# Attention scores in 32-row by 64-column TensorE tiles, with two-head masks and unpadded q and k

**Profiler page.** The page is one execution under the profiler, slowest core; times in us unless marked ns, Lnnn a source line. Parts: engine busy times, 40 slices in busy tenths (PEclk is TensorE's granted clock), DMA queues, the critical chain, the costliest instruction groups (busy, mean ns, idle before and its releaser), DMA issues.

```text
span 2152.9 us, 54779 instructions
## 1 busy us (share of the span) xinstructions
PE 1962.0 (91%) x19222; PEld 1533.1 (71%) x19318; DVE 1927.6 (90%) x3965; ACT 1859.2 (86%) x3851; POOL 1455.8 (68%) x1159
## 2 busy tenths in 40 slices
PE   5699999999999999999999999999999999999997
PEld 2477777777777777777777777777777777777776
DVE  5899999999999999999999999999999999999982
ACT  4898889898888898988989898889888888898982
POOL 2667767667676676676766767677767676676772
PEclk7899999999999999999999999999999999999999
DMA  2033333333323232323233323233333333333323
GB/s 84 22 80 81 84 79 83 79 83 79 83 79 83 75 87 73 89 72 86 76 84 78 85 77 83 78 80 82 79 78 82 80 80 82 80 82 80 83 73 100
DMA packets 99794, 171.33 MB, mean 80 GB/s; under 512 B 56003, under 2 KB 56454, under 8 KB 99622
## 3 DMA queue, kind: packets, MB, share of 16 engines
q1 hardware_dynamic: 99750, 170.76, 30.8%
HBM read 31.59 MB, written 28.31 MB: 28 GB/s over the span
## 4 chain that ended last, share of the span: by engine, by line
PE 56%; DVE 25%; issue 11%; ACT 4%; DMA 1%; SPq 1%; POOL 0%; DVEq 0%; POOLq 0%; ACTq 0%
PE psum L803 22%; PE psum L833 9%; DVE q_win L635 4%; PE psum L946 4%; PE psum L953 3%; PE psum L838 3%; DVE k_win_l L630 3%; DVE q_l L617 3%; PE psum L822 3%; DVE v_l L624 2%; DVE v_l L623 2%; DVE y L649 2%; PE psum L963 2%; DVE x_l L609 2%; DVE leaky L569 2%
## 5 line engine op out<-in xcount | busy, mean ns | idle before, releaser
L717 POOL TENSOR_TENSOR x<-x,leaky 96x384 f32<-96x384 f32 x192 | 192.5, 1002 | 383.3 <-DVE leaky L569 383.3
L803 PE MATMUL psum<-y_a,w_a 128*96 128x384 f32 x1728 | 397.4, 358 | 3.3 <-DMA y_a<-y_low 3.3
L734 POOL TENSOR_TENSOR p_l<-e_sb,p_h 128x512 f16<-128x512 f32 x288 | 379.2, 1343 | 13.5 <-ACT p_h L424 13.5
L741 POOL TENSOR_TENSOR q_head_l<-q_l,consts 128x1536 f16<-128x1536 f16 x96 | 298.0, 3104 | 124.5 <-DVE q_l L617 124.5
L752 POOL TENSOR_TENSOR max_diag<-row_max,consts 128x512 bf16<-128x512 f32 x288 | 292.7, 1044 | 110.7 <-DVE row_max L660 110.7
L803 PE MATMUL psum<-y_b,w_b 128*96 128x384 f32 x1728 | 359.3, 343 | 1.3 <-DMA y_c<-y_low 1.3
L803 PEld LDWEIGHTS psum<-y_b,w_b 128*96 128x96 f32 x1728 | 279.7, 162 | 28.4 <-DMA y_c<-y_low 2.3
L803 PEld LDWEIGHTS psum<-y_a,w_a 128*96 128x96 f32 x1728 | 269.4, 166 | 25.2 <-DMA y_a<-y_low 4.0
L410 ACT ACTIVATE e_sb<-psum 128x512 f32<-128x512 f32 x288 | 172.1, 599 | 111.6 <-PE psum L833 111.6
L575 DVE RECIPROCAL r_sum<-p_sum 128x384 f32<-128x384 f32 x96 | 244.1, 2542 | 0.2
L417 ACT ACTIVATE xn_t<-psum,shift,rstd 128x96 f32<-128x96 f32 x576 | 206.9, 436 | 11.7 <-POOL shift L766 4.8
(11 more groups left out here) (125 smaller groups left out, 5648.9 us busy)
## 6 DMA issues: line engine op xcount, KB each, us to landing
y_b<-y_a SPq DMA_DIRECT2D x96, 367.5 KB, 3.3
x_in<-in_x SPq DMA_DIRECT2D x96, 288.0 KB, 3.0
out<-x SPq DMA_DIRECT2D x96, 288.0 KB, 2.5
y_a<-y_low SPq DMA_DIRECT2D x96, 122.5 KB, 2.3
y_b<-y_low SPq DMA_DIRECT2D x96, 122.5 KB, 2.3
y_c<-y_low SPq DMA_DIRECT2D x96, 122.5 KB, 2.3
y_c<-y_low SPq DMA_DIRECT2D x96, 122.4 KB, 2.3
y_c<-y_low SPq DMA_DIRECT2D x96, 122.2 KB, 2.3
```

Of the source, the lines that this page charges most:

```text
L717: return nc.gpsimd.tensor_tensor(x2_e[:, cols], x2_e[:, cols], leaky[:, cols], ALU.add)
L734: last = nc.gpsimd.tensor_tensor(p_l[:, 2 * j:2 * j + 2, :], e_sb[:, 2 * j:2 * j + 2, :], p_h[:, 2 * j:2 * j + 2, :], ALU.subtract)
L741: nc.gpsimd.tensor_tensor(q_head_l[:, :, :].rearrange("p b (h n) -> p b h n", h=NH), q_l[:, :, :].unsqueeze(2).broadcast_to([128, NB, NH, N]),
L803: mm = nc.tensor.matmul(bank(BK_CONV2[j], slice(0, C), slice(0, HALF)), weights, rhs, start=(m == 0), stop=(m == PER_HALF - 1))
```

**Old kernel.**

| what | before |
|---|---|
| time, median of 3 runs (range) | 2153.88 us (2153.53 to 2154.38) |
| the profiled execution: span | 2152.9 us |
| TensorE products, busy | 1962.0 us (91%) |
| VectorE, busy | 1927.6 us (90%) |
| ScalarE, busy | 1859.2 us (86%) |
| GpSimd, busy | 1455.8 us (68%) |
| q_win copies on VectorE, mean of each of the two | 944 ns, 258 ns |
| k_head on VectorE, 128x1536, mean | 958 ns |
| k_win_h copies on ScalarE, mean of each of the two | 508 ns, 521 ns |
| q_head_h on ScalarE, mean of each of the four | 604 ns |
| q_head_l on GpSimd, 128x1536, mean | 3104 ns |
| in the chain of waits: one bias or maximum product of 512 columns | 0.22 us |
| in the chain: six 256-column score products | 0.66 us |
| first scores, from their first product to the transposes after them | 1007.25 to 1008.59 us |

**Computes.**

```python
xw = x.reshape(B, Cc, nh, WS, nw, WS).transpose(0, 2, 4, 3, 5, 1).reshape(-1, N, Cc)   # 8x8 patches, N = 64
...
qkv = xn @ qkv_w.T + qkv_b          # xn: layer norm over C = 96
q, k, v = (heads(q), heads(k), heads(v))                                  # 4 heads of 16
scores = jnp.einsum('bhnd,bhmd->bhnm', q, k) / jnp.sqrt(jnp.float32(QD)) + bias
attn = jax.nn.softmax(scores, axis=-1)
o = jnp.einsum('bhnm,bhmd->bhnd', attn, v)
...
x = x + o                           # after the output projection
y = conv 1x1 to 2C; y = a * sigmoid(b); y = conv 3x3 (edge padding); leaky relu
return x + y
```

**Change tried.** Each score product now covers one patch and two heads: 32 rows of q or k by 64 output columns, with 128 moving columns. The masks hold two heads in place of four, q and k are not padded, and the two patches of a block and its two pairs of heads go to four different parts of the array. `place` and `STAGES` lay the results out so that the two head pairs write to different banks in each stage, and the bank shared between the pairs is entered only after a semaphore. The exponential, the split of its result and attention times v follow the new layout. The first bank of S and of ST is complete after two of the three stages.

```diff
-    headmask = ((p[:, None] // QD) % NH == np.arange(NH * N)[None] // N).astype(np.float16)
-    head = ((p[:, None] // QD) % NH == np.arange(NH)[None]).astype(np.float32)
+    headmask = ((p[:, None] // QD) % 2 == np.arange(2 * N)[None] // N).astype(np.float16)
+    head = ((p[:, None] // QD) % 2 == np.arange(2)[None]).astype(np.float32)
...
         k_h = sb("k_h", [128, NB, N], F16)
-        q_win = sb("q_win", [128, NB, 128], F16)
-        k_win_h = sb("k_win_h", [128, NB, 128], F16)
-        k_win_l = sb("k_win_l", [128, NB, 128], F16)
-        k_head = sb("k_head", [128, NB, NH * N], F16)
-        q_head_h = sb("q_head_h", [128, NB, NH * N], F16)
-        q_head_l = sb("q_head_l", [128, NB, NH * N], F16)
+        k_l = sb("k_l", [128, NB, N], F16)
+        k_head = sb("k_head", [128, NB, 2 * N], F16)
+        q_head_h = sb("q_head_h", [128, NB, 2 * N], F16)
+        q_head_l = sb("q_head_l", [128, NB, 2 * N], F16)
         row_max = sb("row_max", [128, NB * NH], F32)
...
+        def place(b, head):
+            pair, h = head // 2, head % 2
+            if b >= 4:
+                return 0, 4 * pair + 2 * (b - 4) + h
+            return (2, 1)[pair], 2 * b + h
+        STAGES = (((4, 5), (0, 1)), ((0, 1), (4, 5)), ((2, 3), (2, 3)))
         def BK_C1(phase):
...
                     act.wait_ge(st_done[j], g + 1)
-                    nc.scalar.activation(e_sb[:, 2 * j:2 * j + 2, :].rearrange("p a n -> p (a n)"),
+                    nc.scalar.activation(e_sb[:, j, :],
                                          bank(BK_ST(phase)[j], slice(0, 128), slice(0, 512)), ACT.Exp,
...
-                    act.wait_ge(k_h_done, f + 1)
                     wait_if(act, f - 1, st_done[2], f)
-                    nc.scalar.activation(k_win_h[0:64, :, 0:N], k_h[0:64], ACT.Copy)
-                    nc.scalar.activation(k_win_h[64:128, :, N:2 * N], k_h[64:128], ACT.Copy).then_inc(k_win_done, 1)
                     act.wait_ge(q_h_done, f + 1)
-                    for n in range(NH):
+                    for n in range(2):
                         last = nc.scalar.activation(q_head_h[:, :, N * n:N * n + N], q_h[:, :, :], ACT.Copy, scale=is_head[:, n:n + 1])
                     last.then_inc(q_head_h_done, 1)
-            act.wait_ge(pads_set, 1)
             iterations(act, body)
...
                         r = slice(64 * w, 64 * w + 64)
-                        last = nc.vector.tensor_tensor(by_half(k_win_l[r, :, N * w:N * w + N]), qk_cols(phase, slice(64, 128), w),
+                        last = nc.vector.tensor_tensor(by_half(k_l[r]), qk_cols(phase, slice(64, 128), w),
                                                        by_half(k_h[r]), ALU.subtract)
                     last.then_inc(k_l_done, 1)
                     wait_if(dve, f - 1, s_done[2], f)
-                    nc.vector.tensor_copy(q_win[0:64, :, 0:N], q_h[0:64])
-                    nc.vector.tensor_copy(q_win[64:128, :, N:2 * N], q_h[64:128]).then_inc(q_win_done, 1)
-                    mask = headmask[:, :].rearrange("p (h n) -> p h n", h=NH).unsqueeze(1).broadcast_to([128, NB, NH, N])
-                    nc.vector.tensor_tensor(k_head[:, :, :].rearrange("p b (h n) -> p b h n", h=NH),
-                                            k_h[:, :, :].unsqueeze(2).broadcast_to([128, NB, NH, N]), mask,
+                    mask = headmask[:, :].rearrange("p (h n) -> p h n", h=2).unsqueeze(1).broadcast_to([128, NB, 2, N])
+                    nc.vector.tensor_tensor(k_head[:, :, :].rearrange("p b (h n) -> p b h n", h=2),
+                                            k_h[:, :, :].unsqueeze(2).broadcast_to([128, NB, 2, N]), mask,
                                             ALU.mult).then_inc(k_head_done, 1)
...
                         pool.wait_ge(p_h_done[j], g + 1)
-                        last = nc.gpsimd.tensor_tensor(p_l[:, 2 * j:2 * j + 2, :], e_sb[:, 2 * j:2 * j + 2, :],
-                                                       p_h[:, 2 * j:2 * j + 2, :], ALU.subtract)
+                        last = nc.gpsimd.tensor_tensor(p_l[:, j, :], e_sb[:, j, :], p_h[:, j, :], ALU.subtract)
                     last.then_inc(p_l_done, 1)
                 if there(f):
                     pool.wait_ge(q_l_done, f + 1)
                     wait_if(pool, f - 1, st_done[2], f)
-                    nc.gpsimd.tensor_tensor(q_head_l[:, :, :].rearrange("p b (h n) -> p b h n", h=NH),
-                                            q_l[:, :, :].unsqueeze(2).broadcast_to([128, NB, NH, N]),
-                                            headmask[:, :].rearrange("p (h n) -> p h n", h=NH).unsqueeze(1).broadcast_to([128, NB, NH, N]),
+                    nc.gpsimd.tensor_tensor(q_head_l[:, :, :].rearrange("p b (h n) -> p b h n", h=2),
+                                            q_l[:, :, :].unsqueeze(2).broadcast_to([128, NB, 2, N]),
+                                            headmask[:, :].rearrange("p (h n) -> p h n", h=2).unsqueeze(1).broadcast_to([128, NB, 2, N]),
                                             ALU.mult).then_inc(q_head_l_done, 1)
...
+                def tiles(banks, terms, stage):
+                    last = [None, None]
+                    for step in range(2):
+                        for t, (stationary, moving) in enumerate(terms):
+                            for w in range(2):
+                                for pair in range(2):
+                                    b = STAGES[stage][pair][step]
+                                    j, at = place(b, 2 * pair)
+                                    r = 64 * w + 32 * pair
+                                    last[pair] = nc.tensor.matmul(
+                                        bank(banks[j], slice(64 * w, 64 * w + 64), slice(N * at, N * at + 2 * N)),
+                                        stationary[r:r + 32, b, :], moving[r:r + 32, b, :], start=False,
+                                        stop=(t == len(terms) - 1 and step == 1 and (stage == 2 or stage + pair == 2)))
+                    return last
                 def transpose_back(k):
...
-                    for j in range(3):
+                    def bias_and_max(j):
                         pe.wait_ge(diag_done[j], g + 1)
-                        def block_scores(k, q, stop=False):
-                            for n in range(2):
-                                mm = nc.tensor.matmul(bank(BK_ST(phase)[j], slice(0, 128), slice(256 * n, 256 * n + 256)),
-                                                      k[:, 2 * j + n, :], q[:, 2 * j + n, :], start=False, stop=stop and n == 1)
-                            return mm
                         both = bank(BK_ST(phase)[j], slice(0, 128), slice(0, 512))
                         nc.tensor.matmul(both, bias[:, :], twice(scaled_pos), start=True, stop=False)
-                        nc.tensor.matmul(both, negwin[:, :], max_diag[:, 2 * NH * j:2 * NH * j + 2 * NH, :].rearrange("p h n -> p (h n)"),
+                        nc.tensor.matmul(both, negwin[:, :], max_diag[:, 8 * j:8 * j + 8, :].rearrange("p h n -> p (h n)"),
                                          start=False, stop=False)
-                        if j == 0:
-                            pe.wait_ge(q_head_h_done, g + 1)
-                            pe.wait_ge(q_head_l_done, g + 1)
-                            pe.wait_ge(k_l_done, g + 1)
-                            pe.wait_ge(k_win_done, g + 1)
-                        block_scores(k_win_h, q_head_h)
-                        block_scores(k_win_l, q_head_h)
-                        block_scores(k_win_h, q_head_l, stop=True).then_inc(st_done[j], 1)
+                    terms = ((k_h, q_head_h), (k_l, q_head_h), (k_h, q_head_l))
+                    bias_and_max(0)
+                    bias_and_max(1)
+                    pe.wait_ge(q_head_h_done, g + 1)
+                    pe.wait_ge(q_head_l_done, g + 1)
+                    pe.wait_ge(k_l_done, g + 1)
+                    tiles(BK_ST(phase), terms, 0)[0].then_inc(st_mixed, 1)
+                    bias_and_max(2)
+                    pe.wait_ge(st_mixed, g + 1)
+                    tiles(BK_ST(phase), terms, 1)[1].then_inc(st_done[0], 1)
+                    by_pair = tiles(BK_ST(phase), terms, 2)
+                    by_pair[1].then_inc(st_done[1], 1)
+                    by_pair[0].then_inc(st_done[2], 1)
                 if there(e):
...
                                 o = bank(BK_PV(phase)[pair], slice(r, r + 64), slice(64 * b, 64 * b + 64))
-                                n = slice(N * head, N * head + N)
                                 i, k = slot(phase, 0) % PAIR, NH * b + head
-                                nc.tensor.matmul(o, v_h[:, i, k, :], p_h[:, b, n], start=True, stop=False)
-                                nc.tensor.matmul(o, v_h[:, i, k, :], p_l[:, b, n], start=False, stop=False)
-                                mm = nc.tensor.matmul(o, v_l[:, i, k, :], p_h[:, b, n], start=False, stop=True)
```

(57 more changed lines are left out.)

**Effect.** Slower: a run takes 4.2% more time than it did.

| what | before | after |
|---|---|---|
| time, median (range) | 2153.95 us (2153.53 to 2154.38) | 2243.52 us (2243.35 to 2244.61) |
| ratio | | 1.0417 [1.0402, 1.0431] |
| profiled execution: span | 2152.9 us | 2241.8 us |
| VectorE busy | 1927.6 us | 1740.3 us |
| ScalarE busy | 1859.2 us | 1645.2 us |

The kernel is 4.2% slower, although three engines have 141 to 214 us less to do. From the page of the kernel after: busy time by engine, and the chain that ended last, by engine.

The account below looks back on a forecast made before the run. TensorE was taken as the loop's spine, at about 21.4 us a strip. Per strip 0.87 us lost against 0.63 won gave +0.2 us, +20 us in all: 2170 us, range 2095 to 2225.

Parts of the forecast that it names:

- TensorE wins its wait for y, 0.63 us a strip: Before the first scores: 1.7 us less VectorE work ahead of y removes TensorE's wait, 60.1 us over 96 strips.
- The rate of the tiles: Both score blocks on TensorE: 15.5 ns a tile if row tiles overlap; 24 tiles 0.37 us, 72 tiles 1.1 us.
- The changes of tile shape: TensorE's score blocks: four switches between full-height products and tiles in each block, about 0.1 us each.
- The late exponential: ScalarE in the second scores: exponential begins 2.56 us after the block starts, where it took 1.36.
- The slack: After ScalarE's second normalisation: 0.42 us before the transposes that need it start, absorbing part of ScalarE's 1.3 us delay.
- The first scores by its terms: First-score block on TensorE: from 1.34 to about 1.43 us with tiles and shape changes, 0.09 us lost.
- tiles that do not overlap by rows: Score blocks on TensorE: without row overlap they grow by another 1.2 us a strip, far over 2200 us; no separate chance.
- The strongest way to the other side: Score blocks: free shape changes make the exponential only 0.6 us later, 0.2 lost against 0.63 won, 2110 us; no separate chance.

**Why the prediction was wrong.**

The cause of the 90 us is the order in which the score banks are entered and become complete, not the work. The tiles need two banks at a time, so the first scores wait until VectorE has finished the second half of y, the gated output of the 1x1 convolution, whose banks they take over. And the first bank of the second scores (ST) is complete only after all three biases and maxima and 48 of 72 tiles. ScalarE's exponential hangs on the second of these, the layer norm's shift on the first, and ScalarE's normalisation on both. With the second bank of the first scores (S) moved to one that is free earlier, the two ST banks of one head pair each filled first and the maxima in that order, the same tiles took 2163.91 us, against 2243.52 for the changed kernel and 2155.05 for the one before, measured beside it. The 9 us that are left are 0.10 us a strip (21.49 against 21.39 us).

- **"TensorE wins its wait for y, 0.63 us a strip" failed, and is most of the miss.** The forecast took the wait before the first scores as won once VectorE had 1.7 us a strip less to do ahead of y. The first half of y did come earlier, and the first bias starts at 7.00 instead of 7.86 us after q_h (ScalarE's first copy of a strip). But y's second half ends only 0.24 us earlier (8.27 to 8.03 us): ScalarE runs without a break from q_h to the second gate, 7.46 us, in both kernels, and VectorE now waits for the gates (134.6 us in all, 5.5 before). Before, a bias and two score products filled the time between the two halves of y; now the second bias waits, and the tiles behind it. The transposes after the first scores were forecast 0.54 us earlier (0.63 won, 0.09 lost) and came 0.11 us later, 9.20 to 9.31 us after q_h. 0.65 us times 96 is 62 us of the 74 us between 2170 and 2243.5. Moving the second bank of the first scores to one that only y's first half holds gave back 58 us (2185.7 us).
- **The rate of the tiles was right.** 15.5 ns each were taken from the attention products; 24 tiles take 0.33 us, 14 ns each. That row tiles also overlap was the open point, and they do.
- **The changes of tile shape were right**, about 0.1 us each. The Trainium skill, TensorEngine Tiling (Array Packing), Key Properties, says that changing the tiling mode drains TensorE; the trace agrees that a change costs time, with 0.32 us from a bias to the tiles behind it where a bias alone takes 0.22.
- **The late exponential was right in size:** forecast 2.56 us after the start of the second scores, measured 2.60 (1007.67 to 1010.27), against 1.36 before. Counted from q_h, with the later start of the second scores, it came 1.41 us later (13.57 to 14.98) where 0.66 was forecast.
- **The slack was right in size, but by luck.** 0.42 us were forecast, as a gap between an unbroken ScalarE queue and the transposes behind the second normalisation. The way from the end of that normalisation to the next q_h did shrink, from 3.70 to 3.40 us, so by 0.30. The other 0.18 us lay elsewhere: before, ScalarE was not unbroken. Its first normalisation started 0.66 us after the exponential, when GpSimd's shift had landed, and 0.50 us after it in the changed kernel (1010.27 to 1010.77). The rows of the kernel before, behind the exponential of 1012.95:

```profile
1013.38 0.20 POOL L766 TENSOR_TENSOR shift<-neg_mean,rstd 128x6 f32<-128x6 f32 x1
```

```profile
1013.61 1.08 ACT L417 ACTIVATE xn_t<-psum,shift,rstd 128x96 f32<-128x96 f32 x3
```

  So the sum of a strip is 1.41 - 0.18 - 0.30 = 0.93 us, against 0.66 - 0.42 = 0.24 forecast: 0.69 us or 66 us in all, of which 62 are the step that failed.
- **Three sums were a little off.** 0.24 us times 96 is 23 us, so the forecast's own terms give 2177 and not 2170 us, which is the rest of the 74. The first scores by its terms are 1.34 - 0.66 + 0.37 + 0.4 = 1.45, not 1.43 us. And tiles that do not overlap by rows would add 96 x 15.5 ns = 1.5 us a strip, not 1.2.
- **Missing altogether: the second chain.** Maximum, statistics, diagonals, shift: the shift was already last before (14.19 + 3.50 = 17.69 us, against 13.57 + 3.94 = 17.51 by the exponential). With tiles in the first scores alone, where the exponential is only 0.17 us late, the kernel took 2220.82 us, since the shift came 1.07 us later, about 0.25 us of it by a wait that only that mixture needs. With the second scores reordered and the diagonals with them, the exponential came 0.63 us earlier and the shift 0.60 us later, and the time was 2253.56 us. In the changed kernel the exponential's chain ends 0.42 us behind the shift's (18.92 and 18.50 us), so an earlier exponential alone gives at most that. The moved bank brings both forward.
- **The strongest way to the other side** rested on free changes of shape. They are not free; but even without them the second bias and the first tiles of the first scores would have waited for y.
- **Also not foreseen: instruction fetches.** TensorE's loop body of four strips grew from 1669 to 2241 instructions, counted between two of the loop's branches in the trace, and the instruction packets from 26 to 235. Once in four strips the second scores start late, for example

```profile
1121.04 0.82 PE L842 MATMUL psum<-consts,bias 128*128 128x512 f16 x2 [0.79 <-issue]
```

and such a strip takes 23.41 us on average in place of 22.32. With the kernel before lengthened to 1937 instructions by cutting its score products into shorter ones, packets rose to 213 and the time to 2173.25 us. The stall adds little to the 90 us, since the kernel before had 1.06 us in four strips of another kind: there x_l on VectorE took 2.85 instead of 1.48 us beside GpSimd's p_l ahead of the longest strip. That long x_l came in every turn of the loop before and in none of the changed kernel; with the second scores reordered it came in 16 turns of 20, most of them without a longer strip behind it, and in 5 of 20 with tiles in the first scores alone and with both orders changed. How much of the 0.85 us is its doing stays open.

With the second scores alone in tiles the time was 2258.7 us, slower than the full change; its commonest strip is shorter (21.92 us), and a strip of 25.66 us in each four makes up the difference. A part of that is TensorE's clock: in twelve of these strips it fell to 1.2 GHz during a second stall, and they took 26.2 to 26.9 us, against 24.3 to 25.0 where it did not fall. The one execution with a granted clock of 0.985 took 2241.51 us, as much as the full change. Why there are two stalls in a turn there, and one in the others, stays open.

**What to carry to other kernels.**

Cost a change of tiling by the first bank that it completes and by the banks that it needs at once, not by its total: follow what each consumer waits for first. When a saving lies ahead of a wait, look for the other engine whose queue ends at the same wait, here 7.46 us of ScalarE without a gap; and when two chains meet, write down both arrival times before and after. Count the instructions of a loop body before multiplying small products.

**What the runs showed of the hardware.**

- Tiles of 32 rows by 64 columns overlap fourfold: 128 moving columns each, four started every 0.056 us, so 14 ns each, while a full-array product of 256 columns took 0.11 us.
- A loop body of 1669 TensorE instructions, as the trace counts them, ran without fetches: none of the kernel's 26 instruction packets lies between 286 and 2028 us. Bodies of 1813 to 2245 fetched nine or ten blocks of 16 KB every turn. The longest strip of the four was then 0.55 to 1.46 us longer than the commonest in six kernels and 3.74 us in one, where the clock fell besides. The Trainium skill, Runtime: NRT & Kernel Launch, Instruction fetch mechanics, gives TensorE room for 2048 instructions in blocks of 16 KiB, and says that a taken branch whose target is outside the current window of two such blocks forces a fetch. The block size agrees (3.85 MB in 235 packets). The rest does not: the body of 1669 branched back 20 times without a fetch, and the body of 1813, which the stated room would hold, was fetched anew every turn. The measurement decides.
- TensorE's granted clock can fall in the middle of a loop. In the kernel with the second scores alone in tiles, where TensorE stood 0.96 and then 1.94 us, it went from 2.4 to 1.2 GHz during the second stand. In the changed kernel, with a single stall of 0.7 to 1.3 us a turn, it stayed at 2.4 GHz from 121 to 2216 us. In the kernel before it fell in 8 of the 21 longest strips from strip 9 to strip 89, which then took 22.6 to 22.7 us in place of 22.0.
- VectorE and GpSimd hold each other up where x_l meets p_l. In the kernel before, two rows of one strip overlap:

```profile
996.33 3.42 POOL L734 TENSOR_TENSOR p_l<-e_sb,p_h 128x512 f16<-128x512 f32 x3
```

```profile
997.70 2.85 DVE L609 TENSOR_TENSOR x_l<-x,x_h 96x768 fp32r<-96x768 f32 x1
```

In the next strip they overlap too, but x_l is short and p_l is long:

```profile
1018.01 4.13 POOL L734 TENSOR_TENSOR p_l<-e_sb,p_h 128x512 f16<-128x512 f32 x3
```

```profile
1019.64 1.48 DVE L609 TENSOR_TENSOR x_l<-x,x_h 96x768 fp32r<-96x768 f32 x1
```

So it is not the overlap alone that decides, but who goes first when one p_l ends. Where x_l does, it ends 0.82 us after the end of the p_l that it met, and the next p_l takes 1.87 instead of 1.16 us. Where the next p_l does, x_l ends 0.81 us after the end of that one. Where none was running at its start, in the longer body, x_l took 0.95 us. What decides the turn was not tested.
